# The block number's read and the one-hot's wait set between the two halves of a spread strip

**Profile.** The page is one execution under the profiler, slowest core; times in us unless marked ns, Lnnn a source line. Parts: engine busy times, 40 slices in busy tenths (PEclk is TensorE's granted clock), DMA queues, the critical chain, the costliest instruction groups (busy, mean ns, idle before and its releaser), DMA issues.

```text
span 17235.2 us, 643102 instructions
## 1 busy us (share of the span) xinstructions
PE 12872.2 (75%) x194380; PEld 10846.6 (63%) x194381; DVE 13313.0 (77%) x32211; ACT 7491.8 (43%) x22660; POOL 5956.8 (35%) x5353
## 2 busy tenths in 40 slices
PE   2899999806544888778877888788886677677686
PEld 1667667705444776767766776667776666566576
DVE  4677777466888799778977798779978877578876
ACT  0333333113444555755565556655574212047520
POOL 0777777280221033402332033302340242504315
PEclk9999999999555955576555855585555555595555
DMA  9222222634786688848885788758886754459846
GB/s 356 49 53 54 54 54 55 29 79 160 221 218 166 251 221 223 257 177 237 221 244 174 253 222 231 236 200 230 220 268 199 226 154 158 133 210 312 249 148 170
DMA packets 3886573, 3177.04 MB, mean 184 GB/s; under 512 B 2472820, under 2 KB 3258774, under 8 KB 3886350
## 3 DMA queue, kind: packets, MB, share of 16 engines
q1 hardware_dynamic: 2883486, 1490.02, 33.0%
q0 software_dynamic: 364096, 862.51, 17.4%
q10 hardware_dynamic: 638768, 821.84, 13.2%
HBM read 2026.60 MB, written 1144.88 MB: 184 GB/s over the span
## 4 chain that ended last, share of the span: by engine, by line
PE 43%; issue 9%; DVE 9%; DVEq 3%; ACT 2%; DMA 2%; another core or an unknown queue 1%; ACTq 0%; SPq 0%; POOL 0%; POOLq 0%
PE ps L1178 14%; PE ps L1214 12%; PE ps L1199 8%; PE ps L1238 5%; ACT arena L897 2%; PE ps L1255 1%; PE ps L1231 1%; DVE arena L1720 1%; DVE arena L1736 1%; DVEq L105 1%; DVE arena L1706 1%; DVE arena L1540 1%; PE ps L1130 1%; DMA arena<-key_rows_a 1%
## 5 line engine op out<-in xcount | busy, mean ns | idle before, releaser
L1178 PE MATMUL ps<-arena 128*128 x56160 | 3123.2, 209 | 813.0 <-DVE arena L1706 404.1
L1214 PE MATMUL ps<-arena 128*128 128x49 bf16 x56160 | 2717.1, 217 | 1066.1 <-DVE arena L1736 737.0
L1178 PEld LDWEIGHTS ps<-arena 128*128 128x128 bf16 x56160 | 2675.1, 103 | 1261.5 <-issue 1110.7
L1214 PEld LDWEIGHTS ps<-arena 128*128 128x128 fp8e4 x56160 | 2463.9, 119 | 1227.1 <-issue 1198.2
L1199 PE MATMUL ps<-arena 128*128 x37440 | 1938.4, 209 | 982.8 <-DVE arena L1706 468.0
L1706 DVE TENSOR_SCALAR arena<-arena,iota_row 128x1024 bf16<-128x1024 uint8 x2600 | 1956.4, 752 | 836.5 <-PE ps L1178 817.2
L875 ACT ACTIVATE arena<-ps 128x392 f32<-128x392 f32 (+1 forms) x3900 | 1711.4, 481 | 1821.9 <-PE ps L1178 1812.3
L1199 PEld LDWEIGHTS ps<-arena 128*128 128x128 bf16 x37440 | 1672.8, 113 | 1300.8 <-issue 1215.7
L696 POOL DMA_INDIRECT arena<-chunk_keys,map_a x1040 | 983.1, 945 | 4116.2 <-DMA chunk_rows<-arena 2216.5
L675 POOL DMA_INDIRECT edge_records<-arena x1600 | 1962.9, 1227 | 732.2 <-issue 470.1
L1720 DVE TENSOR_TENSOR arena<-arena 128x392 f32<-128x392 f32 x2340 | 1328.8, 568 | 458.7 <-PE ps L1214 323.2
(11 more groups left out here) (307 smaller groups left out, 18836.1 us busy)
## 6 DMA issues: line engine op xcount, KB each, us to landing
arena<-node_hot_a SPq DMA_DIRECT2D x2340, 256.0 KB
chunk_keys<-arena ACTq DMA_DIRECT2D x1820, 196.0 KB, 1.9
chunk_rows<-arena ACTq DMA_DIRECT2D x1040, 196.0 KB, 2.1
arena<-edge_hot_a SPq DMA_DIRECT2D x1560, 128.0 KB
chunk_gated<-arena ACTq DMA_DIRECT2D x520, 324.0 KB, 2.2
arena<-edge_records SPq DMA_DIRECT2D x1040, 160.0 KB
arena<-edge_records SPq DMA_DIRECT2D x520, 196.0 KB
arena<-edge_hot_b SPq DMA_DIRECT2D x780, 128.0 KB
```

Source lines behind the costliest of these rows:

```text
L1178: last = pe.matmul(psv[:, 2 * r + j // tpb, (j % tpb) * w:(j % tpb + 1) * w], ht4[:, s, j * P:(j + 1) * P], tab_d[:, bass.ds(b * (3 * 2 * ...
L1214: last = pe.matmul(psv[:, bank + r, 0:WK], he4j[:, s % 4, j, :], low_part(i, s, j), start=j == 0 and i == 0, stop=j == C8 - 1 and i == 2)
```

**Old kernel.**

| | before |
|---|---|
| time, median of 3 runs | 17215.46 us (17210.34 to 17223.88) |
| the profiled execution's own time | 17236.92 us |
| its span | 17235.2 us |
| TensorE matmuls busy | 12872.2 us (75%) |
| TensorE weight loads busy | 10846.6 us (63%) |
| VectorE busy | 13313.0 us (77%) |
| ScalarE busy | 7491.8 us (43%) |
| spread matmuls (L1178), 56,160 of them | 3123.2 us busy, 14% of the chain that ended last |

**Computes.**

```python
edge_index = jnp.stack([src, dst])
h = jnp.maximum(_layernorm(x, axis=-1), 0.0)
x = x + _L0_gnn_ref(h, edge_index, edge_attr_40, ...)     # one gated pass, then 4 attention layers
...
x = x + _L1_gnn_ref(h, edge_index, ...)                   # two graph convolutions
...
x = x + _L2_gnn_ref(h, edge_index, edge_attr_40, ...)     # one gated pass
...
x = x + _L3_gnn_ref(h, edge_index, L3_gnn_W, L3_gnn_b)    # one normalised convolution
```

```python
Q = _ln(h @ Wq[i], gq[i], bq[i])
K = _ln(h @ Wk[i], gk[i], bk[i])
qi = Q[src]
kj = K[dst]
...
m = h[dst] @ Wm[i]
aggi = jax.ops.segment_sum(alpha[:, None] * m, src, num_segments=N)
```

**Change tried.** In the spreads, a strip's 24 matmuls are issued as two halves of 12. The next strip's block number is read, and its one-hot waited for, between the halves; the wait for the PSUM buffer stays ahead of the strip. The loop's body has eight strips still, after four strips ahead of it; the first strip of each body reads its number at the body's head. There is one more increment of the `tick` semaphore per strip. `block_number` is the old `block_of` moved out of `walk`.

```diff
--- before.py
+++ after.py
@@ -92,6 +92,14 @@
 READ = object()
 
 
+def block_number(nc, blocks, k):
+    kind, row = blocks
+    _, regs = nc.values_load_multi_w_load_instructions(
+        row[0:1, bass.ds(k, 1)], engines=(kind,), min_val=0, max_val=NB - 1,
+        skip_runtime_bounds_check_because="VectorE clamps it")
+    return regs[0]
+
+
 def walk(nc, eng, n, steps, blocks=None):
 
 
@@ -101,11 +109,7 @@
     W = 2 * U if (n // U) % 2 else U
 
     def block_of(k):
-        kind, row = blocks
-        _, regs = nc.values_load_multi_w_load_instructions(
-            row[0:1, bass.ds(k, 1)], engines=(kind,), min_val=0, max_val=NB - 1,
-            skip_runtime_bounds_check_because="VectorE clamps it")
-        return regs[0]
+        return block_number(nc, blocks, k)
 
     def turn(k, u):
         was_read = None
@@ -1168,18 +1172,37 @@
             def spread(hm_no, ev, w, tpb, blk, tab_no):
                 hold(pe, "pe", (table_ready, tab_no))
 
-                def pick(k, s, b):
+                def half(k, s, b, h):
                     r, s = s % 2, s % 4
-                    pe.wait_ge(ht_made, hm_no * NS + k + 1)
-                    wait(pe, sp_ev, ev + (k - 1) * (C8 // tpb))
-                    pe.sem_inc(tick["pe"], 1)
-                    for j in range(C8):
+                    for j in range(h * C8 // 2, (h + 1) * C8 // 2):
                         for i in range(3):
                             last = pe.matmul(psv[:, 2 * r + j // tpb, (j % tpb) * w:(j % tpb + 1) * w], ht4[:, s, j * P:(j + 1) * P],
                                              tab_d[:, bass.ds(b * (3 * 2 * WK) + i * 2 * WK, w)], start=i == 0, stop=i == 2)
-                    last.then_inc(ht_used, 1)
-
-                walk(nc, pe, NS, [(0, pick, True)], (PE_ENGINE, blk))
+                    if h:
+                        last.then_inc(ht_used, 1)
+
+                def hot(k):
+                    pe.wait_ge(ht_made, hm_no * NS + k + 1)
+                    pe.sem_inc(tick["pe"], 1)
+
+                def strips(k0, n):
+
+                    b = block_number(nc, (PE_ENGINE, blk), k0)
+                    hot(k0)
+                    for u in range(n):
+                        k = k0 + u
+                        wait(pe, sp_ev, ev + (k - 1) * (C8 // tpb))
+                        pe.sem_inc(tick["pe"], 1)
+                        half(k, u, b, 0)
+                        if u + 1 < n:
+                            b_next = block_number(nc, (PE_ENGINE, blk), k + 1)
+                            hot(k + 1)
+                        half(k, u, b, 1)
+                        b = b_next
+
+                strips(0, U)
+                with pe.Fori(0, (NS - U) // (2 * U)) as i:
+                    strips(i * (2 * U) + U, 2 * U)
 
             def hot_there(hl, k, s):
```

**Forecast.** The prediction took TensorE to bound the layer spreads. Gains of 156 us (layers), 68 us (gated) and 42 us (second and third convolution), together 266 us, gave 16,950 us; it predicted 16,960 us, 8 times in 10 between 16,740 and 17,230.

**Outcome.** The kernel now needs 1.1% more time.

The kernel after takes 17412.51 us (median of 6 runs, 17390.45 to 17432.65) against 17219.67 us before (6 runs): a ratio of 1.0111, 95% interval 1.0098 to 1.0124. It is slower by 193 us, or 0.08 us for each of the 2,340 spread strips.

A forecast was written before the change was run, and what follows sets the result against it.

The forecast's parts named there:

- What bounds the spreads: In the layer spreads TensorE is the limit: VectorE's comparison waits 107.2 us for its matmuls in the second layer's.
- The rate follows the columns, so the array, not the issue, sets it: Spread strips load in 1.10 us with 81 columns, 1.24 us with 98; so slower matmuls cover more of the stop.
- a stop that issued matmuls could cover: In spread strips, matmuls already issued must cover each of two shorter stops; in layers, half of 0.30 us is gained.
- For the layers: Layer spreads: half of 0.30 us gained per strip, 0.15 us over 1,040 strips, 156 us.
- For the second and third convolution spreads: Second and third convolution spreads: 0.08 us gained per strip, 42 us for 520 strips.
- For the gated ones: Two gated spreads: TensorE gains about 0.13 us per strip before VectorE is the limit, 68 us for 520 strips.
- the increment: In the spread strips the change adds a semaphore increment; the prediction named it and gave it no size.
- The rival: Spreads: the read empties TensorE's queue wherever it stands; 0.08 us more per strip, 17,400 us; chance of slower 0.15.
- VectorE as the new limit: Gated spreads: one-hot and shuffle take VectorE 0.75 and 0.45 us, so it limits after TensorE gains about 0.13 us.
- Its upper bound: For the summed gain of 266 us in the spreads: at most 1261.5 less 404.1 us.

**Why the prediction was wrong.**

The change puts a semaphore increment of TensorE's sequencer, one per strip, into a stretch where the sequencer's own list of instructions sets the time of a strip. (The sequencer runs the engine's program: it hands the matmuls to the array, and executes reads, address arithmetic and semaphore instructions itself.) Net, that is the main cause: with this one increment left out and everything else of the change kept, the kernel took 17214.24 us against 17187.59 before (ratio 1.0019), where the change has 1.0111. So 0.92% of its 1.11%, about 158 us or 0.07 us per strip, is the increment. The same increment added alone to the kernel before costs 328 us, and taking away the one that the kernel before has gives 227 us (16960.09 us). The moved read and wait are not neutral beside it: by themselves they cost the four layer spreads 107 us and gain 76 us in the two gated and the two later convolution spreads. With the increment on top that gain is gone.

**What bounds the spreads: half right.** The prediction said TensorE, from the waits of VectorE and ScalarE for its matmuls, and that held. But TensorE is two things here. In a layer strip of the kernel before the array loads 24 weights in 1.24 us and then stands 0.23 us; the sequencer's records and its issue of matmuls follow one another through all 1.47 us: three address calculations, 24 matmuls issued in short order, the read of 302 ns with its address, the values of two waits, the increment.

**The step that failed: "The rate follows the columns, so the array, not the issue, sets it".** The rate inside the burst of 24 follows the columns. The strip doesn't follow the array: in the third convolution spread of the kernel before, the 24 loads take 0.86 us at full clock and 1.21 us at half clock, and the strips start 1.33 to 1.37 us apart in the one case and 1.39 us in the other. The array's rate mostly decides how much of the strip shows as a stop. From there the prediction went on to a stop that issued matmuls could cover. In the kernel before they covered the read already: it began while the array still had 14 of its 24 weight loads to do, since the sequencer issues them far ahead of the array. The place in the program, ahead of the strip's matmuls, was not the place in time. Moving the read to the middle put it where five loads were left, and in the layer spreads the stops moved with it, to 0.31 to 0.51 us between the halves.

**Its terms, one by one.** For the layers it had 0.15 us less per strip, 156 us in all. Their strips took 0.13 to 0.16 us more, 161 us in all, and still 107 us more with the added increment left out: in the second layer spread the read took 0.525 us there on average, where it had 0.360, and the wait for the PSUM buffer 0.07 us more. For the second and third convolution spreads it had 42 us; with the increment left out they gained 49 us, with it nothing. For the gated ones it had 68 us; they gained 27 us without the increment and lost 17 us with it. What was gained came from the sequencer and not from cover: 22 matmuls issued in one go took it 0.28 us in a convolution strip, in two parts the same matmuls cost 0.07 us less. That the convolutions' gain without the increment comes near the forecast is luck.

**A term left without a price: the increment.** The prediction named it ("it adds one semaphore increment") and left it out of the sum. Its record is 51 ns long, but the sequencer's next instruction starts 151 ns after it. Between the halves part of that passes beside the issue of twelve matmuls, and it lengthens the sequencer's list by 0.116 us. The strip loses 0.07 us of that on average, and 0.14 us where the increment is added at the boundary (328 us over 2,340 strips).

**The rival came near by its time, 17,400 us, and only in part by its reason.** It had the read empty TensorE's queue wherever it stands, with 0.08 us more per strip. The stop in the middle opened as it said, and in the layer spreads the read alone in the middle did cost 0.03 to 0.07 us per strip. But in the gated and later convolution spreads it gained 0.06 to 0.08 us, and that kernel took 17224.36 us against 17243.27 before. What the rival lacked was the increment.

**VectorE as the new limit** in the gated spreads was not reached. The profile after puts 664.2 us of TensorE's idle time down to VectorE's one-hot; the kernel without the added increment has 625.7 us put down to it and takes only 0.19% more than before. The wait is named because it is the last thing ahead of the matmul. The room that the prediction gave TensorE there, 0.13 us per strip, was too small as well: without the increment that the kernel before has, the gated strips got 0.15 and 0.18 us shorter. Its upper bound, 1261.5 less 404.1 us, takes idle time before matmuls off idle time before weight loads, which are two different stretches; the forecast doesn't rest on it.

**What stays open.** The read takes 0.30 us at its shortest and 0.57 us in other places of the loop. In the first three layer spreads its mean is 354 ns before, 449 ns after, and 464 to 484 ns with only the read moved; in the later convolution spreads it falls from 363 ns to 305 ns after. This goes with the layers carrying the loss and the convolutions none, but no run changed the read's length by itself. What lengthens it (its place among the queued matmuls, the fetch of instructions, the traffic to SBUF) wasn't separated. Nor was it tested why the wait for the PSUM buffer grows in the layer spreads.

**What to carry to other kernels.**

Before moving a register read or a wait, look at when the sequencer executes it, not where it stands in the program: an engine that issues far ahead may have hidden it already. Where the engine's stop per tile stays while its data wouldn't need it, and the tile takes nearly the same time at either clock, count the sequencer's own instructions (reads, address arithmetic, waits with computed values, increments) and shorten that list; here one increment that nothing waits for is worth 1.34%. A releaser named for an idle stretch is the last one, so test it with a kernel that keeps the wait and drops something else. And compare by stage: a total that stays the same can be a gain in one kind of stage and a loss in another, as with the read moved alone.

**What the runs showed of the hardware.**

- A semaphore increment that TensorE's sequencer runs by itself has a record of 51 ns and holds the next instruction back for 151 ns; address calculations of 41 to 60 ns are followed by the next instruction after 99 to 139 ns. The lengths of these records understate the cost two to three times.
- The sequencer issued 22 matmuls in about 0.31 us, ahead of an array that needed 1.1 us for them, and a read of a register went on beside nine weight loads.
- In a spread whose clock changed on the way, the 24 weight loads of a strip took 0.86 us at full clock and 1.21 us at half clock, while the strips started 1.33 to 1.37 us and 1.39 us apart: the sequencer set their time.
- The read of a block number from SBUF took 296 ns at least, with a median of 309 ns over the nine spreads before and 322 ns after. The Trainium skill ("DMA: Bandwidth & Descriptors", section "Latency and other measured facts") gives a floor of about 600 ns for a `tensor_load`, which is what the trace calls this read; here the measurement is half of it, and it decides.
- The same read takes longer at some places of the loop than at others, in a layer spread by up to 0.27 us, in each turn again; the cause is open.
